# A two-layer transformer block on eight cores: the first feed-forward begun in the last pair of heads, and its element-wise work spread anew over VectorE, ScalarE and GpSimd

## The edit

The gate and up steps of batch 0 are issued inside pair 31, between its last scores, in the PSUM regions `ms` and `st`, with gates kept in a free slot of `outT`; the tokens of batch 0 go through the path of the attention's inputs (`normalise_tokens(B)`, `transposed_x(B)`). The down product of batch 0 comes before the last output projection, whose halves use a bank each. All normalisations of the feed-forward are done by ScalarE with scale and shift, where GpSimd now also computes the shift (`roots_and_shifts`: the root, then one product of 8 columns); GpSimd adds the results to `x_all`. ScalarE masks the own tile (`mask_own`, eight activations) and VectorE sums it with one reduction (`pick_own`). In the other pairs two visits of the maxima are put ahead of the moments. The rest of the diff is removal of functions that are not called any more, and semaphores.

```diff
--- before.py
+++ after.py
-TOKENS_AT = 4
+TOKENS_AT = 5
...
+MASK_IN_STEP, PICK_IN_STEP = {2: 2, 7: 3}, {4: 2, 9: 3}
+
+        wide_of = lambda b, k: wide[(2, 0, 2, 0, 1, 0)[k]] if b == 0 else wide[k % 3]
+        gates_of = lambda b, f: outT[:, (ALL + f) % SLOTS] if b == 0 else hT[:, f]
...
                 scores(0, 0, c)
-            for g in range(ALL):
+            for g in range(ALL - 1):
                 pair(g)
...
                 pe.wait_ge(xn_ready, B + n + 1)
-                if n == 0:
+                pe.wait_ge(turned_done, n)
+                if n == 1:
                     pe.wait_ge(av_free, 2 * ALL)
                 else:
-                    pe.wait_ge(turned_done, n)
-                if n >= 2:
...
                     pe.wait_ge(turned_done, b + 1)
-                if 2 * FT * b + k >= 3:
+                if b > 0:
                     pe.wait_ge(ms_free, 2 * FT * b + k - 2)
                 for r in range(2):
-                    mm = nc.tensor.matmul(wide[k % 3][:, r * CH:(r + 1) * CH], wf[:, r * FT + f, :],
+                    mm = nc.tensor.matmul(wide_of(b, k)[:, r * CH:(r + 1) * CH], wf[:, r * FT + f, :],
...
                     for i in range(TILES):
-                        mm = nc.tensor.matmul(av[:, i * P:(i + 1) * P], hT[:, f, i * P:(i + 1) * P], wf[:, 2 * FT + f, :],
+                        mm = nc.tensor.matmul(av[:, i * P:(i + 1) * P], gates_of(b, f)[:, i * P:(i + 1) * P], wf[:, 2 * FT + f, :],
                                               start=(f == 0 and i % 4 == 0), stop=(f == FT - 1), skip_group_check=True)
...
-            sum_keys(ALL - 1)
-            tokens(0)
+            g = ALL - 1
+            for kt in range(4):
+                for c in ((1, 0) if kt + 1 < 4 else (1,)):
+                    scores(g, kt + 1, c)
+                for c in range(CHUNKS):
+                    weigh(g, kt, c)
+                if kt == 0:
+                    sum_keys(g - 1)
+                if kt == TURN_X:
+                    transposed_x(B)
             pe.wait_ge(consts_done, 4)
-            pe.wait_ge(exps, PER_PAIR * ALL)
             for k in range(2):
                 pe.wait_ge(*release[k])
-            for b in range(B):
+            gate_up(0, 0)
+            scores(g, 5, 1)
+            pe.wait_ge(exps, PER_PAIR * g + unit(3, 0) + 1)
+            gate_up(0, 1)
+            scores(g, 6, 1)
+            weigh(g, 4, 1)
+            weigh(g, 5, 1)
+            pe.wait_ge(ms_free, 1)
+            gate_up(0, 2)
+            scores(g, 7, 1)
+            pe.wait_ge(ms_free, 2)
+            gate_up(0, 3)
+            weigh(g, 6, 1)
+            weigh(g, 7, 1)
+            pe.wait_ge(exps, PER_PAIR * ALL)
+            gate_up(0, 4)
+            release[0] = release[1] = (ms_free, 3)
+            sum_keys(g)
+            pe.wait_ge(ms_free, 4)
+            gate_up(0, 5)
+            tokens(1)
+            down(0)
+            for half in range(2):
+                project_out(B - 1, half)
+            for b in range(1, B):
                 for k in range(2 * FT):
-                    if k == TOKENS_AT and b > 0:
+                    if k == TOKENS_AT:
                         tokens(b + 1)
                     if (b, k) == (1, 2):
-                        pe.wait_ge(*release[0])
+                        for half in range(2):
+                            pe.wait_ge(*release[half])
                     gate_up(b, k)
-                if b == 0:
-                    release[0] = (ms_free, 2 * FT)
-                    for half in range(2):
-                        project_out(B - 1, half)
-                    tokens(1)
...
                     act.wait_ge(attended, 2 * (b - 1))
-                normalised(TILES, lambda i: x_all[:, b * TILES + i, :], lambda i: y[:, i, :], xn_ready)
+                normalised(TILES, lambda i: x_all[:, b % B * TILES + i, :], lambda i: y[:, i, :], xn_ready)
...
             high_differences(1)
-            for g in range(ALL):
+            for g in range(ALL - 1):
                 pair(g)
-            drain_av(ALL - 1, 1)
-            drain_sums(ALL - 1)
...
             def drain_tokens(n):
-                act.wait_ge(turned_full, n + 1)
+                act.wait_ge(turned_full, n)
                 copy(xT[:, n % 2], av[:]).then_inc(turned_done, 1)
-            drain_tokens(0)
-            for b in range(B):
+            def gate(b, k):
+                act.wait_ge(ms_act, done.next())
+                nc.scalar.activation(sg[k % 3], wide_of(b, k)[:, 0:CH], ACT.Silu).then_inc(sg_ready, 1)
+            def normalise_ffn_tokens(n):
+                b = n % B
+                normalised(TILES, lambda i: x_all[:, b * TILES + i, :], lambda i: xn[:, n % 2, i, :], xn_ready)
+            def normalise_last_out(half):
+                if half == 0:
+                    act.wait_ge(ffn_added, 1)
+                normalised(4, lambda i: bank[half][:, i * P:(i + 1) * P], lambda i: y[:, 4 * half + i, :], normed)
+            def normalise_down(b):
+                if b > 0:
+                    act.wait_ge(*((ffn_added, b) if b > 1 else (attended, 2 * B)))
+                normalised(TILES, lambda i: av[:, i * P:(i + 1) * P], lambda i: y[:, i, :], down_read)
+            def mask_own(b):
+                act.wait_ge(ffn_added, b + 1)
+                if b > 0:
+                    act.wait_ge(own_picked, b)
+                for i in range(TILES):
+                    last = nc.scalar.activation(picked[:, i * P:(i + 1) * P], x_all[:, b * TILES + i, :], ACT.Copy,
+                                                scale=at["own"][:, i:i + 1])
+                last.then_inc(own_masked, 1)
+            g = ALL - 1
+            for kt, c in UNITS:
+                exponentials(g, kt, c)
+                if (kt, c) == (0, 0):
+                    drain_av(g - 1, 1)
+                if (kt, c) == (1, 0):
+                    drain_sums(g - 1)
+                    normalise_tokens(B)
+                if (kt, c) == (3, 0):
+                    drain_x(B)
+                if (kt, c) == (4, 1):
+                    drain_av(g, 0)
+                if (kt, c) == (5, 1):
+                    gate(0, 0)
+                    gate(0, 1)
+            gate(0, 2)
+            gate(0, 3)
+            drain_av(g, 1)
+            gate(0, 4)
+            drain_sums(g)
+            gate(0, 5)
+            normalise_ffn_tokens(1)
+            drain_tokens(1)
+            normalise_ffn_tokens(2)
+            normalise_down(0)
+            for half in range(2):
+                normalise_last_out(half)
+            for b in range(1, B):
                 for k in range(2 * FT):
-                    if k == TOKENS_AT and b > 0:
+                    if k == TOKENS_AT:
                         drain_tokens(b + 1)
-                    act.wait_ge(ms_act, done.next())
-                    nc.scalar.activation(sg[k % 3], wide[k % 3][:, 0:CH], ACT.Silu).then_inc(sg_ready, 1)
-                if b == 0:
-                    drain_tokens(1)
+                    gate(b, k)
+                    if k == 2 and b > 1:
+                        normalise_down(b - 1)
+                if b == 2:
+                    act.wait_ge(late_loaded, DMAS)
+                if b > 1:
+                    mask_own(b - 2)
+                normalise_ffn_tokens(b + 2)
...
                             minus_maxima1(b + 1, 0, maxima_bank)
+                    if b < 0 and s in MASK_IN_STEP:
+                        mask_own(MASK_IN_STEP[s])
...
                         key_differences(g + 2)
+                    if kt == 5 and g == ALL - 1:
+                        roots_and_shifts(TILES)
                     for h in range(2):
...
                     roots_and_shifts(4)
-                if g % PAIRS == PAIRS - 4 and batch_of(g) + 1 < B:
+                if g % PAIRS == PAIRS - 4 and batch_of(g) + 1 < B or g == ALL - 2:
                     roots_and_shifts(TILES)
-            for _ in range(5):
-                inverse_roots()
...
-                    inverse_roots()
+            def add_down(b):
+                roots_and_shifts(TILES)
+                pool.wait_ge(down_read, b + 1)
+                x = x_all[:, b * TILES:(b + 1) * TILES, :]
+                nc.gpsimd.tensor_tensor(x, x, y[:], ALU.add).then_inc(ffn_added, 1)
+            def zero_queries(b):
                 nc.gpsimd.memset(queries1[:, b].rearrange("p n g q -> p (n g q)").bitcast(F32), 0.0).then_inc(queries_zeroed, 1)
-                if b > 0:
-                    pick_own(b - 1)
-            inverse_roots()
+            roots_and_shifts(TILES)
+            add_down(0)
+            for half in range(2):
+                roots_and_shifts(4)
+                add_out(B - 1, half)
+            zero_queries(0)
+            zero_queries(1)
+            roots_and_shifts(TILES)
+            for b in (2, 3):
+                add_down(b - 1)
+                if b == B - 1:
+                    inverse_roots(B // 2)
+                roots_and_shifts(TILES)
```

(147 more changed lines are left out.)

## The program it belongs to

```python
x = x + _layernorm(attention0(_layernorm(x), wq, wk, wv, wo))       # causal, rotary, B, T, D = 4, 1024, 128
x = x + _layernorm(ffn0(_layernorm(x), w_gate, w_up, w_down))
x = x + _layernorm(attention1(_layernorm(x), w_qkv, b_qkv, w_o, b_o))  # 16 heads of 8
x = x + _layernorm(block1(_layernorm(x), ...))   # attention over the batches, 2 of 8 experts

def ffn0(x, w_gate, w_up, w_down):               # HIDDEN = 384, the weights are int32 / 127
    h = silu(x @ wg.T) * (x @ wu.T)
    return h @ wd.T
```

## Where the time went without the edit

| | us |
|---|---|
| median of the runs | 1565.88 |
| profiled execution, its own time | 1561.49 |
| its span on the slowest core (core 2) | 1559.7 |
| PE, DVE, POOL, ACT busy over the span | 1359.3, 1129.0, 943.6, 681.6 |
| granted TensorE clock of the eight cores | 0.942 to 0.949 |
| pair 31: last sum of keys on GpSimd ends, PE's sum of keys starts | 1094.80, 1094.85 |
| last pair's inverses: load issued; a load lands after (median) | 1103.45; 3.9 |
| scaling of the last pair (VectorE) | 1116.89, 1.22 long |
| eight normalisations by VectorE with GpSimd idle, at 1122.41 | 2.14 |
| turn of a batch's tokens on PE, at 1137.12 | 1.04 |
| late weights: load issued | 1142.84 |
| core's own first queries on PE, at 1224.41 | 1.24 |

### Its profile

The page is one execution under the profiler, slowest core; times in us unless marked ns, Lnnn a source line. Parts: engine busy times, 40 slices in busy tenths (PEclk is TensorE's granted clock), DMA queues, the critical chain, the costliest instruction groups (busy, mean ns, idle before and its releaser), DMA issues. The chain is left out here.

```text
span 1559.7 us, 27848 instructions; the slowest of 8 cores (1548.1 to 1559.7 us)
## 1 busy us (share of the span) xinstructions
PE 1359.3 (87%) x10568; PEld 795.3 (51%) x10568; DVE 1129.0 (72%) x1891; ACT 681.6 (44%) x972; POOL 943.6 (61%) x732
## 2 busy tenths in 40 slices
PE   3699999999999999999999999998687578988296
PEld 1255545556645555665555566554464344544164
DVE  4788898887798888779888877972468776553623
ACT  1145545554455554444554444454112345675032
POOL 2178877887678887768887876888233533420000
PEclk8699999999999999999999999999799789999588
DMA  3001100100000100000100000101040000000000
GB/s 112 4 7 31 29 20 21 36 24 20 20 21 20 33 27 21 20 21 20 36 24 20 24 21 21 36 17 44 14 152 1 0 1 1 2 1 2 0 0 8
DMA packets 19972, 36.37 MB, mean 23 GB/s; under 512 B 3904, under 2 KB 13824, under 8 KB 19456
## 3 DMA queue, kind: packets, MB, share of 16 engines
q1 hardware_dynamic: 19840, 34.59, 7.6%
HBM read 33.50 MB, written 0.52 MB: 22 GB/s over the span
## 5 line engine op out<-in xcount | busy, mean ns | idle before, releaser
L1268 POOL TENSOR_TENSOR area<-area 128x640 f32<-128x640 f32 (+5 forms) x256 | 335.6, 1337 | 2.7 <-ACT area L1035 2.5
L538 PE MATMUL st<-ops 64*128 64x512 f32 (+3 forms) x2304 | 278.5, 359 | 27.9 <-ACT area L1035 17.0
L1497 DVE TENSOR_REDUCE mxs<-ms 128x2 f32<-128x1024 f32 (+3 forms) x283 | 237.0, 866 | 75.2 <-PE ms L503 69.7
L1035 ACT ACTIVATE area<-st 128x1024 f32<-128x1024 f32 (+3 forms) x256 | 198.4, 806 | 199.8 <-PE st L538 105.7
L538 PEld LDWEIGHTS st<-ops 64*128 64x128 f32 x2304 | 194.9, 186 | 155.8 <-issue 126.1
L1393 DVE TENSOR_TENSOR extra<-ms,area 128x1024 f32<-128x1024 f32 x128 | 153.8, 1221 | 73.5 <-PE ms L474 72.9
L1228 POOL TENSOR_TENSOR rstd<-var,neghalf 128x8 f32<-128x8 f32 (+3 forms) x34 | 52.1, 1531 | 255.9 <-DVE var L1410 255.8
L564 PE MATMUL av<-area 128*64 128x512 f32 (+3 forms) x1024 | 198.4, 502 | 2.2 <-ACT area L1035 2.2
L1268 POOL TENSOR_TENSOR area<-area,p_more 128x768 f32<-128x768 f32 (+3 forms) x128 | 172.5, 1368 | 1.1 <-ACT p_more L1035 1.1
L962 ACT ACTIVATE ops<-area 128x1024 fp32r<-128x1024 f32 x96 | 101.5, 1057 | 107.2 <-DVE area L1393 77.1
L1497 DVE TENSOR_REDUCE mxs<-st 128x2 f32<-128x1024 f32 (+2 forms) x101 | 121.1, 1203 | 34.2 <-PE st L495 17.9
(11 more groups left out here) (192 smaller groups left out, 2432.3 us busy)
## 6 DMA issues: line engine op xcount, KB each, us to landing
area<-inverse SPq DMA_DIRECT2D x64, 256.0 KB, 3.9
area<-wmoe SPq DMA_DIRECT2D x8, 514.0 KB, 11.1
w<-wl SPq DMA_DIRECT2D x32, 128.0 KB, 2.1
w<-wl SPq DMA_DIRECT2D x32, 64.0 KB, 1.8
rows<-area SPq DMA_DIRECT2D x128, 2.0 KB
area<-late SPq DMA_DIRECT2D x1, 1622.5 KB, 8.5
x_all<-x_in SPq DMA_DIRECT2D x1, 1536.0 KB, 14.8
area<-rope SPq DMA_DIRECT2D x1, 1024.0 KB, 11.7
```

The lines of the kernel that those rows point to most:

```text
L538: last[h] = nc.tensor.matmul(st_pair[c][:, h, a - c * CH:CH], k[r], q[r, a:z], start=(kt == 0 and n == 0), stop=(n == len(products) - 1), ...
L1035: nc.scalar.activation(p0[(TILES * g + kt) % SPARE][:, :, a:z], st_pair[c][:, :, a - c * CH:CH], ACT.Exp, scale=SCALE0).then_inc(exps, 1)
L1268: done = nc.gpsimd.tensor_tensor(total[:, cols], total[:, cols], this[:, cols], ALU.add)
L1497: last = nc.vector.tensor_reduce(columns[:, c if i >= 4 else 2, :, i], source[:, :, off:off + width], AX.X, ALU.max)
```

## On the chip

New time over old: 0.9721, so faster.

The changed kernel takes 1523.63 us (median of four runs, the lowest 1520.16), the kernel before 1564.78 us in the same comparison. The ratio is 0.9721, with an interval of 0.9667 to 0.9776: 43.7 us less (35 to 52). The profiled executions, 1561.49 and 1524.72 us, lie 36.8 us apart, and it is this difference that the traces explain. 1538 us were forecast, 1525 at the least.

What follows compares the result with a forecast made beforehand. The prediction took a serial chain through VectorE, GpSimd and TensorE to bound the stretch between the last pair and the second layer; 13, 13 to 14 and 3 us summed to 30, 28 kept: 1538 us, range 1525 to 1554.

Steps and rivals of the forecast that it cites:

- The last output projection would start 5 us earlier: Seam between layers: with gates 0 to 3 inside the last pair, the projection starts near 1113 us, 5 us early.
- The projection's halves back to back would save 8 us: Last output projection: both halves back to back save about 10 us, less 2 us for a bank freed late.
- the two terms: Last output projection: its earlier start and its halves back to back, together 13 us.
- Three batches would win 13 to 14 us: Loop over batches: a batch takes 18.5 to 19.5 us, saving 4 to 5 us each, 13 to 14 for three.
- counter-case: Moment chains one after the other, 24 us a batch, and a stretched last pair: about 1572 us; chance of slower 0.04.
- The second layer would begin 3 us sooner for GpSimd's last pick: Start of the second layer: the last pick leaves GpSimd's path to the keys, 3 us.
- The sign: Whole kernel: faster by over 1% with chance 0.86, within 1% 0.10, slower 0.04.

## Afterwards

### Why the time fell by 43.7 us, where the prediction had 28

**The step that failed first is one that the prediction didn't have.** It spoke of the last pair and the feed-forwards alone; the two visits that the diff puts ahead of the moments, in nine pairs of heads, were in no term of its sum. They are the largest single cause of the result: with that line alone changed the old kernel took 1540.76 to 1545.86 us against 1560.44 to 1564.63 (ratio 0.9885, 0.9857 to 0.9913), 18 us less. (A visit is VectorE's reduction of one PSUM region to maxima, which frees the region.) In each of these pairs TensorE waits, in order, for VectorE to empty a PSUM bank. VectorE did three short instructions for a layer norm first, and in the pair looked at closely GpSimd took their result up only 3.7 us after they were done. They lasted 2.9 us, since two of them took 1.65 and 0.78 us where they take 0.17 when GpSimd is idle. Without a fall of the clock such a pair lost 2.2 us, or 1.2 to 1.8 where a projection follows; where the granted clock fell to one half in the wait it lost 3.2 to 4.6. On the eight cores the clock stood at the lower level for 6.8 to 17.1 us within the pairs before, and never after the change. The Trainium skill, page "TensorE: Matmul & The Clock Gate", section "HAM oscillation — how this bites in real kernels", describes the same cost: waits between bursts of products put the clock down, and the next burst runs at half. The trace agrees on the cost, with six products at 1.65 us instead of 0.89; the waits there are for DMA and longer than the 1.58 us measured here. The forecast could have had this term: the line stands in the diff, and of the stretches of 100 us between 100 and 900 us of the kernel before, on its slowest core, those with a clock below 1.00 (0.97 to 0.98) all hold such pairs.

**The last output projection would start 5 us earlier: it started 0.4 us later**, 42.2 against 41.8 us after the sums of keys of the last pair but one went out, in medians over the cores, as all the times below that name no row. The estimate took it to wait for the inverse sums alone. On the slowest core the scaling was done at 1088.8 us, but the down product of batch 0 stood ahead of the projection in TensorE's queue until 1093.4, and took 8.58 us, most of it at the lower clock, where 5.62 had been counted.

**The projection's halves back to back would save 8 us: they saved 11.5.** From its first product to the first gate of batch 1 it takes 14.3 us (42.2 to 56.5) instead of 25.8. Together the two terms come near, 11.1 us measured and 13 forecast, but by luck: the first was missed and the second exceeded, since the down product now runs ahead of the projection and not between it and the gates. What carries both is the place of the gates. With the gates of batch 0 behind the last pair, all else as changed, the kernel took 1533.42 us in one run instead of 1520.16 to 1524.72, and the projection came 9 us later.

**Three batches would win 13 to 14 us: they won 8.0** (from the first gate of batch 1 to the last down product 55.0 us instead of 63.0). The reason given was sound: GpSimd's zeroing and picking stretched VectorE's normalisation from 2.14 to 6.88 us, and with both moved elsewhere in the old kernel it took 2.14 us again and the kernel 1551.95 in one run, beside 1560.44 to 1564.63. But the stretch has only two steps from one down product to the next, of 24 us each before; from its first gate to its down product batch 1 took 14.5 us before and 12.7 after, so it won 1.8 us and not 4 to 5. Batch 2 does come 18.2 us after batch 1, a little better than forecast. Batch 3 takes 24.1, as before. There ScalarE's mask (2.45 us) and VectorE's sum (1.93 us) stand ahead of the statistics of the tokens, ScalarE takes 3.2 us for eight normalisations, and TensorE waits 4.6 us for gates. These are the serial chains that the prediction had named as its counter-case, at 24 us a batch, and they came true for one batch of three. That the mask and the sum cause it is read from the trace; no run leaves them out in this place. The row of the changed kernel's TensorE:

```profile
1153.79 6.44 PE L690 MATMUL st<-xT,extra 128*128 128x512 f32 x8 [4.60 <-DVE area L1471]
```

**The second layer would begin 3 us sooner for GpSimd's last pick: it lost 4.3 us** (from the last down product to the first scores 69.9 us instead of 65.6). The pick didn't vanish, it moved to engines that stand in the same chain. ScalarE and VectorE of the changed kernel between the splits of the keys and the maxima:

```profile
1191.39 2.45 ACT L1137 ACTIVATE area<-x_all,area 128x128 f32<-128x128 f32 x8
...
1198.36 1.91 DVE L1669 TENSOR_REDUCE area<-area 128x128 f32<-128x1024 f32 x1
```

With seven of eight masks and the sums of two batches left out, this stretch fell to 65.4 us and the kernel to 1515.13 in one run.

In sum, the part that was forecast at 28 us measures 18.8 (14 to 23; the changed kernel with the visits put back took 1541.20 to 1543.67 us), or 14.7 in the medians of the traces, and the part not forecast at all about as much again. The two make 36.8 us, as the profiled executions do; that is near the low end of the measured 35 to 52, and what may lie above it no run here assigns. The sign was right, the size was not, and the range ended 1.4 us above the result. What no run here separates is the share of the clock in the 20 us of the pairs. An estimate from the traces is 17 to 18.5 us for the waits (nine pairs at their losses without a fall of the clock) and the rest, about 2 to 6 us by core, for the clock.

On the stretched instructions, the Trainium skill, page "SBUF — State Buffer", section "Who interferes with whom", says that a `tensor_scalar` in a two-port mode contends with GpSimd, and that a VectorE instruction with two inputs in SBUF contends with a GpSimd instruction that reads SBUF, but not with one that only writes. The traces agree: eight `TENSOR_SCALAR` took 6.88 instead of 2.14 us beside memset and products, and eight `SCALAR_TENSOR_TENSOR` 5.71 us beside products and 2.19 beside a memset.

### What to carry to other kernels

Read every hunk of a diff for what it does in the hottest loop: a reordering of two short instructions that recurs in nine pairs brought as much as a rebuilt stage. Where an engine drains a PSUM bank that TensorE waits for in order, drain first and do the bookkeeping after, for the wait costs more again when the granted clock falls. And work moved off an engine is saved only if the engine that gets it isn't in the same chain: ask, for each stage, who is waiting behind the mask or the sum.

### What the runs showed that was not expected

- TensorE had been busy for 24.34 of 27 us and then waited 1.58 us; the granted clock fell to one half late in the wait and stayed there for 6.8 us. Each of the nine pairs has such a wait on every core, 72 in all: in 22 the clock fell within 0.6 us of its end, in the others not, and it fell in no other pair. After the change TensorE's longest wait in the pairs is 0.65 us.
- `SCALAR_TENSOR_TENSOR` of SBUF operands is stretched by GpSimd's products (eight took 5.71 instead of 2.19 us) and isn't by a memset, while eight `TENSOR_SCALAR` of SBUF operands are stretched by both.
- Eight normalisations of 128x128 by ScalarE, with a scale and a shift for each partition, took 3.20 us, 0.40 us each, against 0.27 each on VectorE; GpSimd's root of eight columns took 1.64 us, of four 1.01 and of two 0.70.
- Three switches between the tables for exponentials and for silu, 1.28 us each, lay in the last pair, and the six gates there still paid.
